# Both heads' context in one plain fp32 product of 256 moving columns, in the score banks

## What was changed

The context of both heads of a pair becomes one plain fp32 product per batch row: the probabilities lie with the two heads side by side (`probs_t[:, b]`, 256 columns), and four matmuls take the place of eight. The results go to the score banks, two batch rows to a bank, and are split from there; `ps_tc` is renamed `ps_rows` and keeps the other uses, `kv` is renamed `kv_mix`. On TensorE the probability transposes, the reduced queries and the context stand together, the fourth output product stands ahead of them, the second one directly behind the scores, and the third ahead of the first expansion. The scaling of the even head's probabilities moves from ScalarE to GpSimd, and VectorE's order follows; the rotation's last part becomes two functions (`rope_last`, `rope_halves`).

```diff
@@ -133,8 +133,8 @@
         turned = sb("turned", [P, QT, GB, S])
         q_r, k_r = sb("q_r", [P, GB, S]), sb("k_r", [P, GB, P])
         probs = sb("probs", [P, 2, GB, P])
-        probs_t = sb("probs_t", [P, 2, GB, S])
-        ctx_hi, ctx_lo = sb("ctx_hi", [P, 2, GB, S], fp32r), sb("ctx_lo", [P, 2, GB, S], fp32r)
+        probs_t = sb("probs_t", [P, GB, 2, S])
+        ctx_hi, ctx_lo = sb("ctx_hi", [P, GB, 2, S], fp32r), sb("ctx_lo", [P, GB, 2, S], fp32r)
 
         stats = sb("stats", [P, GB, nc.vector.BN_STATS_DIM])
         halves, mean, spread, var_eps = sb("halves", [P, GB, 2]), sb("mean", [P, GB, 1]), sb("spread", [P, GB, 1]), sb("var_eps", [P, GB, 1])
...
-            def scale_odd(t):
-                pool.wait_ge(inv_ready, 2 * (t.n - 2) + 2)
-                nc.gpsimd.tensor_tensor(probs[:, 1], probs[:, 1], inv_sum[:, 1].unsqueeze(2).broadcast_to([P, GB, P]),
-                                        ALU.mult).then_inc(probs_ready[1], 1)
+            def scale_probs(t, side):
+                pool.wait_ge(inv_ready, 2 * (t.n - 2) + side + 1)
+                nc.gpsimd.tensor_tensor(probs[:, side], probs[:, side], inv_sum[:, side].unsqueeze(2).broadcast_to([P, GB, P]),
+                                        ALU.mult).then_inc(probs_ready, 1)
...
-            def scale_even(t):
-                act.wait_ge(inv_ready, 2 * (t.n - 2) + 1)
-                for b in range(GB):
-                    last = nc.scalar.activation(probs[:, 0, b], probs[:, 0, b], ACT.Copy, scale=inv_sum[:, 0, b:b + 1])
-                last.then_inc(probs_ready[0], 1)
-
             def take_probs_t(t, side):
                 act.wait_ge(pt_done, 2 * (t.n - 2) + side + 1)
-                nc.scalar.activation(probs_t[:, side], ps_s[side][:, :].rearrange("p (b s) -> p b s", b=GB),
+                nc.scalar.activation(probs_t[:, :, side], ps_s[side][:, :].rearrange("p (b s) -> p b s", b=GB),
                                      ACT.Copy).then_inc(pt_ready, 1)
 
-            def take_ctx(t, side):
-                act.wait_ge(ctx_done, 2 * (t.n - 2) + side + 1)
-                nc.scalar.activation(ctx_hi[:, side], ps_tc[:, :].rearrange("p (b s) -> p b s", b=GB),
+            def take_ctx(t, half):
+                act.wait_ge(ctx_done, 2 * (t.n - 2) + half + 1)
+                nc.scalar.activation(ctx_hi[:, 2 * half:2 * half + 2].rearrange("p b h s -> p (b h s)"), ps_s[half][:],
                                      ACT.Copy).then_inc(ctx_hi_done, 1)
 
...
-            def rest_of_ctx(m, side):
-                dve.wait_ge(ctx_hi_done, 2 * m + side + 1)
-                nc.vector.tensor_tensor(ctx_lo[:, side], ps_tc[:, :].rearrange("p (b s) -> p b s", b=GB),
-                                        ctx_hi[:, side].bitcast(fp32), ALU.subtract).then_inc(ctx_lo_done, 1)
+            def rest_of_ctx(t, half):
+                dve.wait_ge(ctx_hi_done, 2 * (t.n - 2) + half + 1)
+                rows = slice(2 * half, 2 * half + 2)
+                nc.vector.tensor_tensor(ctx_lo[:, rows].rearrange("p b h s -> p (b h s)"), ps_s[half][:],
+                                        ctx_hi[:, rows].rearrange("p b h s -> p (b h s)").bitcast(fp32),
+                                        ALU.subtract).then_inc(ctx_lo_done, 1)
 
...
                     rope_whole(n - 1, 1, 2)
-                if t.runs(3):
-                    rest_of_ctx(n - 3, 1)
                 if t.runs(0):
                     rest_of_q(t, 0)
+                add_out(t, 0)
                 if t.runs(1):
-                    rope_halves(n - 1, 1, 2)
-                add_out(t, 0)
+                    rope_last(n - 1, 1, 2)
                 if t.runs(2):
                     maxima(t, 0)
                     maxima(t, 1)
+                add_out(t, 1)
+                if t.runs(1):
+                    rope_halves(n - 1, 1)
+                if t.runs(2):
+                    inverses(t, 0)
                 if t.runs(0):
                     rest_of_q(t, 1)
-                if t.runs(2):
-                    inverses(t, 0)
-                add_out(t, 1)
+                add_out(t, 2)
                 if t.runs(2):
                     inverses(t, 1)
                 if t.takes_rows():
-                    x_lo(t.g + 1, 0, ps_tc)
+                    x_lo(t.g + 1, 0, ps_rows)
                 if t.runs(0):
                     rope_whole(n, 0, p % 2)
-                add_out(t, 2)
-                if t.takes_rows():
-                    x_lo(t.g + 1, 1, ps_tc)
                 if t.splits(2):
                     v_lo(t, 0)
+                if t.takes_rows():
+                    x_lo(t.g + 1, 1, ps_rows)
+                add_out(t, 3)
                 if p == 0 and t.has_group():
                     dve.wait_ge(kvt_hi_done, t.g + 1)
-                    nc.vector.tensor_tensor(kvt_lo[:], ps_tc[:], kvt_hi[:].bitcast(fp32), ALU.subtract).then_inc(kvt_lo_done, 1)
+                    nc.vector.tensor_tensor(kvt_lo[:], ps_rows[:], kvt_hi[:].bitcast(fp32), ALU.subtract).then_inc(kvt_lo_done, 1)
+                if t.takes_rows():
+                    x_lo(t.g + 1, 2, ps_rows)
                 if t.runs(0):
-                    rope_halves(n, 0, p % 2)
-                if t.takes_rows():
-                    x_lo(t.g + 1, 2, ps_tc)
-                add_out(t, 3)
+                    rope_last(n, 0, p % 2)
+                if t.runs(0):
+                    rope_halves(n, 0)
...
-                at_least(pe, pt_ready, 2 * (t.n - 3) + 2)
+                at_least(pe, ctx_lo_done, 2 * (t.n - 3) + 2)
...
             def transpose_probs(t, side):
-                pe.wait_ge(probs_ready[side], t.n - 1)
+                pe.wait_ge(probs_ready, 2 * (t.n - 2) + side + 1)
                 for b in range(GB):
                     last = nc.tensor.transpose(ps_s[side][:, b * S:(b + 1) * S], probs[:, side, b], ident[:])
                 last.then_inc(pt_done, 1)
 
-            def mix_context(t, side):
-                if not t.runs(2):
-                    return
+            def mix_context(t):
                 m = t.n - 2
-                pe.wait_ge(pt_ready, 2 * m + side + 1)
-                if side == 0 and t.p == 2:
-                    pe.wait_ge(kv_ready, t.g + 1)
-                at_least(pe, ctx_lo_done, 2 * m + side)
+                pe.wait_ge(pt_ready, 2 * m + 2)
+                if t.p == 2:
+                    pe.wait_ge(kv_mix_done, t.g + 1)
                 for b in range(GB):
-                    last = nc.tensor.matmul(ps_tc[:, b * S:(b + 1) * S], kv[:, b], probs_t[:, side, b], start=True, stop=True)
-                last.then_inc(ctx_done, 1)
+                    last = nc.tensor.matmul(ps_s[b // 2][:, b % 2 * 2 * S:(b % 2 + 1) * 2 * S], kv_mix[:, b],
+                                            probs_t[:, b].rearrange("p h s -> p (h s)"), start=True, stop=True)
+                    if b % 2:
+                        last.then_inc(ctx_done, 1)
 
             def out_product(t, b):
                 if not t.runs(3):
                     return
                 m, parity = t.n - 3, t.pair(3) % 2
+                if b % 2 == 0:
+                    pe.wait_ge(ctx_lo_done, 2 * m + b // 2 + 1)
                 if b == 0:
-                    pe.wait_ge(ctx_lo_done, 2 * m + 2)
                     if t.splits(3):
                         pe.wait_ge(v_lo_done, 2 * m + 2)
                     else:
                         loads = (4 * (t.g - 1) if t.p >= 3 else 4 * (t.g - 2)) + t.pair(3) // 2 + 1
                         pe.wait_ge(v_loaded[parity], 16 * loads)
                 at_least(pe, acc_added, GB * m + b)
...
                 query(t, 0)
                 out_product(t, 0)
                 scores(t)
+                out_product(t, 1)
                 query(t, 1)
-                out_product(t, 1)
+                out_product(t, 2)
                 if t.takes_rows():
-                    at_least(pe, ctx_lo_done, 2 * (n - 3) + 2)
-                    x_transposes(t.g + 1, 0, ps_tc)
+                    if t.splits(3):
+                        pe.wait_ge(v_lo_done, 2 * t.pair(3) + 2)
+                    x_transposes(t.g + 1, 0, ps_rows)
                 expand(t, 0)
+                if t.splits(2):
+                    if t.splits(3):
+                        pe.wait_ge(v_lo_done, 2 * t.pair(3) + 2)
+                    if t.takes_rows():
+                        pe.wait_ge(xt_lo_done, GB * (t.g + 1) + 1)
+                    v_product(t, 0)
                 if t.takes_rows():
                     pe.wait_ge(xt_lo_done, GB * (t.g + 1) + 1)
-                    x_transposes(t.g + 1, 1, ps_tc)
-                out_product(t, 2)
-                if t.splits(2):
-                    at_least(pe, ctx_lo_done, 2 * (n - 3) + 2)
-                    if t.takes_rows():
-                        pe.wait_ge(xt_lo_done, GB * (t.g + 1) + 2)
-                    v_product(t, 0)
+                    if t.splits(2):
+                        pe.wait_ge(v_lo_done, 2 * t.pair(2) + 1)
```

(108 more changed lines are left out.)

## The program it belongs to

```python
q_hk   = (layernorm(x) @ Wq.T).reshape(B, S, H, K)
q_big  = rope(einsum('bshk,hkq->bshq', q_hk, w_kc_q))        # 384 channels
kv_r   = rope(kv_c)                                          # 128 channels
q_r    = einsum('bshq,hqr->bhsr', q_big, W_qr)               # 64 channels
k_r    = einsum('bld,hdr->bhlr', kv_r, W_kr)
attn   = softmax(einsum('bhsr,bhlr->bhsl', q_r, k_r), axis=-1)
ctx_c  = einsum('bhsl,bld->bhsd', attn, kv_r)                # the context
ctx    = einsum('bhsd,hkd->bhsk', ctx_c, w_kc_kv)
x      = x + ctx.transpose(0, 2, 1, 3).reshape(B, S, H * K) @ Wo.T
x      = x + moe(layernorm(x))
```

## Baseline

| | before |
|---|---|
| time, median of 3 runs | 3617.57 us (3616.89 to 3619.36) |
| profiled execution | 3618.64 us, span 3616.9 us |
| TensorE busy (matmul / weight load) | 3454.8 us, 96% / 2449.3 us, 68% |
| VectorE busy | 2499.3 us, 69% |
| ScalarE busy | 1359.1 us, 38% |
| GpSimd busy | 1425.6 us, 39% |
| granted TensorE clock, mean | 0.991 |

### Its profile

One profiled execution on the slowest core, in us unless ns is written; L12 is line 12 of the kernel. 1 busy time (PEld: TensorE's weight loads), 2 busy tenths in 40 slices (PEclk: granted clock), 3 DMA queues, 4 the chain that ended last, 5 costly groups with the idle time before them and its releaser, 6 DMA issues. The chain is left out here.

```text
span 3616.9 us, 54584 instructions
## 1 busy us (share of the span) xinstructions
PE 3454.8 (96%) x18080; PEld 2449.3 (68%) x18080; DVE 2499.3 (69%) x4498; ACT 1359.1 (38%) x4073; POOL 1425.6 (39%) x1178
## 2 busy tenths in 40 slices
PE   6999999999999999999999999999999999799999
PEld 4667777777777777777777777777777776344343
DVE  5667776767766776767676767676767766677775
ACT  3443333333333333333333333333333333333333
POOL 5534433343334343434343434333343433233343
PEclk9999999999999999999999999999999999899999
DMA  6444343435353534343444434343535344211121
GB/s 214 159 166 161 120 164 119 166 118 166 114 166 117 166 124 155 128 156 128 150 136 133 148 135 152 123 156 118 166 117 166 123 151 154 83 63 67 64 70 53
DMA packets 155408, 482.62 MB, mean 133 GB/s; under 512 B 14316, under 2 KB 27116, under 8 KB 137988
## 3 DMA queue, kind: packets, MB, share of 16 engines
q1 hardware_dynamic: 155140, 479.06, 39.6%
HBM read 422.38 MB, written 56.62 MB: 132 GB/s over the span
## 5 line engine op out<-in xcount | busy, mean ns | idle before, releaser
L403 POOL TENSOR_TENSOR rot<-rot,turned 128x512 f32<-128x512 f32 x768 | 976.9, 1287 | 1323.1 <-DVE turned L626 698.5
L466 ACT ACTIVATE probs<-ps_s,neg_max 128x128 f32<-128x128 f32 x1024 | 364.3, 382 | 522.2 <-DVE neg_max L595 522.2
L577 DVE TENSOR_TENSOR q_lo<-ps_q,q_hi 128x512 fp32r<-128x512 f32 x256 | 177.1, 692 | 480.1 <-ACT q_hi L461 480.1
L696 PE MATMUL ps_q<-xt_hi,wq_ring 128*128 128x512 f32 x1024 | 428.8, 419 | 37.5 <-issue 32.6
L696 PE MATMUL ps_out<-v_ring,ctx_hi 128*128 128x512 f32 x1024 | 415.0, 405 | 9.6 <-DVE acc L591 5.4
L698 PE MATMUL ps_q<-xt_hi,wq_ring 128*128 128x512 f32 x1024 | 405.9, 396 | 0.0
L697 PE MATMUL ps_q<-xt_lo,wq_ring 128*128 128x512 f32 x1024 | 405.0, 395 | 0.0
L698 PE MATMUL ps_out<-v_ring,ctx_lo 128*128 128x512 f32 x1024 | 401.8, 392 | 0.0
L582 DVE TENSOR_TENSOR ctx_lo<-ps_tc,ctx_hi 128x512 fp32r<-128x512 f32 x256 | 175.8, 687 | 326.0 <-ACT ctx_hi L483 326.0
L697 PE MATMUL ps_out<-v_ring,ctx_hi 128*128 128x512 f32 x1024 | 400.4, 391 | 0.0
L591 DVE TENSOR_TENSOR acc<-ps_out,acc 128x512 f32<-128x512 f32 x512 | 348.8, 681 | 26.4 <-PE ps_out L698 18.8
(11 more groups left out here) (138 smaller groups left out, 6130.2 us busy)
## 6 DMA issues: line engine op xcount, KB each, us to landing
wq_ring<-wq_split SPq DMA_DIRECT2D x240, 512.0 KB, 3.2
v_ring<-v_split SPq DMA_DIRECT2D x120, 1024.0 KB, 4.8
kcq_ring<-kcq_split SPq DMA_DIRECT2D x240, 384.0 KB, 3.1
xn<-x_dram SPq DMA_DIRECT2D x16, 1024.0 KB, 7.4
acc<-x_dram SPq DMA_DIRECT2D x32, 512.0 KB, 3.7
attended<-acc SPq DMA_DIRECT2D x32, 512.0 KB, 3.7
out_dram<-result SPq DMA_DIRECT2D x64, 256.0 KB, 2.0
y_rest<-attended SPq DMA_DIRECT2D x12, 1024.0 KB, 5.6
```

What stands on the lines that cost most here:

```text
L403: nc.gpsimd.tensor_tensor(rot[:, at, j], rot[:, at, j], turned[:, j], ALU.add).then_inc(rot_sum, 1)
L466: last = nc.scalar.activation(probs[:, side, b], ps_s[side][:, b * P:(b + 1) * P], ACT.Exp, bias=neg_max[:, side, b:b + 1], accum_out=row_ ...
L577: nc.vector.tensor_tensor(q_lo[:, side], ps_q[:], q_hi[:, side].bitcast(fp32), ALU.subtract).then_inc(q_lo_done, 1)
L696: nc.tensor.matmul(out, w_hi, x_hi, start=i == 0, stop=False)
```

## Measured

The kernel now needs 2.3% less time.

| | before | after |
|---|---|---|
| time, median | 3617.23 us (3615.07 to 3619.36) | 3534.94 us (3533.69 to 3537.64) |
| ratio, 95% interval | | 0.9774 (0.9757 to 0.979) |
| span of the profiled execution | 3616.9 us | 3532.8 us |
| VectorE / ScalarE / GpSimd busy | 69 / 38 / 39% | 72 / 35 / 44% |

The account below looks back on a forecast made before the run. The prediction took TensorE, busy 96% of the span, to bound the attention stage. Its terms, 13 + 20 - 3 = 30 us gained, gave 3588 us, 8 in 10 between 3564 and 3611; faster 0.82.

Parts of the forecast that it names:

- The slot's own gain: In each of 128 slots: fewer changes between plain fp32 and split fp32r passes, 0.1 us a slot net, 13 us.
- The bank: At each group's end: first mix, moved into the score banks, needn't wait for the last xt_lo; 20 us gained.
- The first group: In the first group GpSimd also splits weights and now scales both heads: 3 us given back.
- The risk that was named: Second output product, ahead of second query, waits for ps_out bank: 0.5 us every slot, 64 us added, about 3651 us.

## Looking back

### Why the prediction was wrong

**The main cause it missed: the hardware loop's jump.** Half of the gain, 41 of 82 us, came from the 12 jumps, for which the prediction counted nothing. It took from one slot without a jump that TensorE's matmuls follow one another without a break, and added up only what the change removes in a slot and at the bank. The kernel before stood idle on TensorE for 32.6 us at these places, listed as "issue", and the prediction took that, without saying so, as a price that the change would leave. It is not fixed. What was measured fits an instruction stream of TensorE that runs ahead of its matmuls, but not past a wait that is not yet met. Before, the last instructions of the loop waited for a subtraction of VectorE that ended only 0.6 us before they ran; only then could the jump begin, and the next group's query started 4.1 to 4.6 us after that subtraction, nearly 3 us after TensorE had run dry. In the changed kernel the last event that the loop's end waits for ends 0.7 us before its context product begins, the jump lies under that product and the 2 us of expansion, and 0.34 us of idle time is left of 2.96. Two runs show it. With one wait added ahead of the jump, met 0.7 us before TensorE reached it, and its work and order untouched, the changed kernel took 3581.3 us instead of 3534.9 and idled 33.8 us at the jumps; at the three group ends without a jump the same wait cost nothing, the next query starting 0.23 us behind the last pass as usual. With nothing but the second head's context product and its wait moved behind the jump, the old kernel went from 3619.8 to 3592.0 us; the 13.5 us of idle time that stayed there followed the wait for the next rows, the next late one ahead of the jump.

The Trainium skill (Runtime: NRT & Kernel Launch, section "Instruction fetch mechanics") says that a taken branch whose target lies outside the current two-page window forces a fetch before execution can go on. The trace agrees so far that the instruction queues moved three packets from 1357 to 1361 us, around one turn of the kernel before (queue, kind: packets, MB, share of 16 engines):

```profile
q8 instruction: 2, 0.03, 4.2%
q14 instruction: 1, 0.01, 0.5%
```

At each of its 12 jumps a packet of 16 KB on q8 began 2.8 to 3.3 us ahead of the first query and took 0.9 to 1.4 us; in the 8 us ahead of the query at the ends of the second and the fifteenth group, which have no jump, there was none. The trace does not name the engine that a queue serves, so that this fetch is TensorE's is argued; how the 4.1 to 4.7 us divide between a fetch and the rest of the jump, no run here shows.

**The clock, a second price of the same gap.** Behind 7 of the old kernel's 12 gaps, listed as 2.5 to 3.0 us long, the granted clock fell to 1.2 GHz in the next query, which then took 4.35 us instead of 2.84: 10 us. Behind the other 5, of 2.6 to 2.9 us, it did not fall; what parts the two, no run here shows. Behind the changed kernel's short gaps, and behind gaps of 0.8 to 1.4 us in the old kernel with the second context product moved behind the jump, it stayed at 2.4 GHz; with the late wait put into the changed kernel it fell behind 9 of 12. The prediction did not count it.

**The slot's own gain: right.** Predicted were 0.1 us a slot, 13 us, from fewer changes between plain fp32 and fp32r; measured were 0.12 us, 14 us in the 117 slots behind the first group. The reason was half right. The prediction said that 256 columns for two heads cost what 2 x 128 cost; with the changed kernel's context product made as eight matmuls of 128 columns at the same place the slot took 0.06 us longer, so about half of this gain belongs to the wider matmuls.

**The bank: right in kind, too small.** Predicted were 20 us from the wait for the next rows' subtraction; the last slots of the second to the fifteenth group gained 28. With that wait alone put back the changed kernel took 29 us longer, 24 of them at the wait itself. The wait list showed 21.2 us in 15 slots, but a matmul's end is modelled and lies behind the next one's start: start to start the same wait was 1.58 us, not 1.41, and 22 us in these 14 groups. Some 3 of the other 6 us were waits ahead of the row transposes, which the prediction left out; the kernel before has them in its list and the changed kernel, where the transposes stand in other places, does not:

```profile
PE ps_tc L704 <- DVE xt_lo L566: 3.6, 14, 0.5
```

No run took the rest apart.

**The first group: right in kind, too small.** 3 us back were predicted, with GpSimd scaling both heads; it grew by 4.2 us, although its last slot, free of the same wait, fell from 31.4 to 28.7 us; in the three variants of the changed kernel that were run it took up to 3.4 us more still, so a size read from one execution is rough. Whether GpSimd's scaling is the reason was not tested.

**The risk that was named did not come.** The prediction feared that the second output product, moved ahead of the second query, waits for its only bank, by 0.5 us in every slot. This product now needs its bank within the scores. VectorE after the change (start, duration, line, operation), with the scores at 1518.02 and that product at 1519.11:

```profile
1517.66 0.68 DVE L570 TENSOR_TENSOR q_lo<-ps_q,q_hi 128x512 fp32r<-128x512 f32 x1
1518.26 0.68 DVE L586 TENSOR_TENSOR acc<-ps_out,acc 128x512 f32<-128x512 f32 x1
```

The addition ended at 1518.94, 0.17 us ahead, close to the 0.2 us that were forecast, and waits for additions made 5.3 us in the whole run.

### What to carry to other kernels

Here a hardware loop's jump lay hidden only where no wait near the end of its body was met late: look for the last semaphore ahead of the jump, and put late-dependent work behind the jump, or long independent work between that semaphore's wait and the jump. Read "issue" lines at a loop's top as time that a change of order can win or lose, and look at the granted clock just behind such gaps. Price a wait from start to start, since modelled matmul ends make the listed idle time too short.

### What the runs showed of the hardware

- From the end of the last late event ahead of the jump to the first matmul behind it 4.1 to 4.7 us passed in four kernels: after a `ctx_lo` in the old kernel and in the new one with the late wait, after an `xt_lo` in the old kernel with the second context product moved behind the jump and in the new one with the wait for the rows put back (4.3 to 4.7 there).
- A wait that is met before TensorE reaches it can still cost time where a jump follows: 46 us at 12 jumps here, and nothing at three group ends without one.
- Plain fp32 with four matmuls of 256 moving columns took 1.64 us in an ordinary slot, eight of 128 columns 1.81 us, at the same count of columns; 0.10 us of that comes back in the expansion behind, which took 2.26 us against 2.16.
